# Four more graphs take their attention probabilities through DRAM, and all five engines' orders of calls are new

## The chip, the cores and the metric

One Trainium2 chip, all 8 cores, one launch. Each core works alone on 8 of the 64 graphs. The metric is the device time of the slowest core in microseconds.

## What is computed

Each graph has 128 nodes of 384 features, with an adjacency matrix `adj` of 128x128. Four blocks follow one another, each with a residual and a layer norm; cut to its core:

```python
def reference(x, adj, ...):        # x (64, 128, 384), adj (64, 128, 128), f32
    x = _layernorm(x + _L0_gnn_ref(x, adj, ...))   # attention, 12 heads of 32, masked by adj
    x = _layernorm(x + _L1_gnn_ref(x, adj, ...))   # 2 layers: softmax(h h^T) * adj, three linears, norm
    x = _layernorm(x + _L2_gnn_ref(x, adj, ...))   # attention, 12 heads, bias 2 * adj, output projection
    x = _layernorm(x + _L3_gnn_ref(x, adj, ...))   # 2 layers: exp(left/right scores) * adj, linear, norm
    return x

# attention in blocks 0 and 2, per graph and head
scores = einsum('bqhd,bkhd->bhqk', q, k) * scale + bias
p = softmax(scores, axis=-1)
out = einsum('bhqk,bkhd->bqhd', p, v)
```

## The kernel before

A core takes its 8 graphs as 4 pairs. A call such as `heads_product(k, g)` names pair k and graph g (0 or 1) of the pair; k from 0 to 3 is block 0 and k from 4 to 7 is block 2, for the pairs 0 to 3 again. Blocks 1 and 3 have calls like `linear(k, s, g, r)` and `left_right(k, s, i)`, s being their layer. All blocks of all pairs are interleaved: block 2 of pair 3 (k = 7) runs beside block 3 of pair 0 (called with k = 4).

Every product with weights is done by `split_matmul` (lines 98 to 106) as three matmuls, since each factor is kept as a high and a low part (fp32r): lines 102, 103 and 104. A weight comes in over DMA as `raw`; ACT makes its high part (`split_high`) and DVE its low part (`split_low`, line 1760).

Attention of one graph, for the calls that the change touches:

- PE makes the scores of 12 heads (`head_scores`, line 654). DVE takes them out of PSUM with the edge bias and the negative maximum (`score_max`, line 1813), four heads to a call, into the tile `scores`.
- ACT does the exponentials into the tile `probs` with the row sums (`exponentials`, line 1282). For the first call of a graph it waits for the `heads_product` of the pair before, since that one reads `probs`.
- In block 2, DVE makes `largest` (line 1827) and the row scale (`heads_inverse`, lines 1843 and 1849), and POOL multiplies the probabilities by it, four heads to an instruction (`scale_probs`, line 2797).
- The product with the values needs the probabilities with the keys on the partitions. A usual graph has 12 transposes on PE (`transpose_probs`, line 665, four to a call) into PSUM and three copies back into `probs` by ACT (`probs_out`, line 1290).
- A graph in the list `EXCHANGED` (line 319; before: all four graphs of k = 2 and 3) goes another way: DVE transposes the whole tile in blocks of 32x32 from `probs` into `scores` (`turn_probs`, line 1838), SP stores `scores` to a tensor in DRAM (`part_probs`, line 509) and loads it back with the blocks in their places by four DMAs (`join_probs`, line 517). `scores`, `probs` and the instructions on them have for such a graph the columns in another order (`blocks`, `head_of`). The next `score_max` of that graph number waits for the store.
- PE multiplies (`heads_product`, line 682), for an exchanged graph after a wait for its four loads.

Each engine runs its instructions in the order in which its program calls them, and these orders are written out by hand as long lists of calls: `load_and_store` for SP, which issues all DMAs, `tensor_program`, `scalar_program`, `vector_program` and `gpsimd_program`. Semaphores tie the engines together, and whatever waits holds up all that stands behind it on its engine. PE further waits for a bank of PSUM to be read out before it writes it again (`banks.claim`).

Of the kernel before, what the change touches and what calls it, by code (L numbers as in the profile page):

```python
# [318 lines left out]
EXCHANGED = [(2, 0), (2, 1), (3, 0), (3, 1)]  # L319
# [3 lines left out]
def exchanges(k, g):  # L323

    return sum(1 for n in EXCHANGED if n[1] == g and n[0] <= k)

# [119 lines left out]
def load_and_store(sp, core, a, out, spare):  # L446
# [80 lines left out]
    load_first(1)  # L527
    load_first(2)
    load_first(3)
# [4 lines left out]
    load_adj(0, 0, 2)  # L534
    load_x(3, 4, 8)
    load_adj(1, 2, 8)
    load_v_bias(0)
    load_matrix(3)
    load_rows1(0)
    load_rows1(1)  # L540
    load_adjT(0)
    load_matrix(4)
# [3 lines left out]
    load_v_bias(1)  # L546
    part_probs(2, 0)
    load_adjT(1)
    join_probs(2, 0)
    load_o_bias()  # L550
    part_probs(2, 1)
    load_matrix(8)
    join_probs(2, 1)
# [3 lines left out]
    join_probs(3, 1)  # L557
    load_matrix(10)
    load_matrix(9)
# [28 lines left out]
def tensor_program(pe, core):  # L588
# [269 lines left out]
    transpose_probs(0, 0, 0)  # L858
    project_k(1, 1)
    project_k(1, 2)  # L860
    transpose_probs(0, 0, 1)
    transpose_probs(0, 0, 2)
    project_q(1, 0)
    project_q(1, 1)
    project_q(1, 2)
    transpose_probs(0, 1, 0)
    heads_product(0, 0)
    transpose_probs(0, 1, 1)
    transpose_probs(0, 1, 2)
    turn_heads(0, 0)  # L870
# [13 lines left out]
    project_q(2, 1)  # L884
    transpose_probs(1, 0, 0)
    project_k(2, 2)
    transpose_probs(1, 0, 1)
    transpose_probs(1, 0, 2)
    project_v(2, 0)
# [3 lines left out]
    transpose_probs(1, 1, 1)  # L893
    turn_heads(1, 0)
    transpose_h(0, 0, 1)
    linear(0, 0, 0, 0)
    project_v(2, 1)
    transpose_x(3, 0)
# [3 lines left out]
    project_k(3, 0)  # L902
    project_k(3, 1)
    head_scores(2, 1)
    project_q(3, 0)
    project_q(3, 1)
    transpose_probs(1, 1, 2)
    project_k(3, 2)
    heads_product(1, 1)
    similarity(0, 0, 1)  # L910
    turn_heads(1, 1)
    project_v(3, 0)
# [5 lines left out]
    linear(0, 0, 1, 1)  # L918
    transpose_delta(0, 0, 1)
    transpose_h(1, 0, 1)  # L920
    linear(0, 0, 1, 2)
    similarity(1, 0, 0)
    heads_product(2, 0)
    project_q(3, 2)
# [4 lines left out]
    linear(1, 0, 0, 2)  # L929
    similarity(1, 0, 1)  # L930
    transpose_h(0, 1, 0)
    head_scores(3, 0)
    linear(1, 0, 1, 0)
    transpose_delta(1, 0, 0)
    project_v(3, 1)
    context(1, 0, 0)
    heads_product(2, 1)
    linear(0, 1, 0, 0)
    linear(1, 0, 1, 1)
    transpose_h(0, 1, 1)  # L940
    linear(0, 1, 0, 1)
    transpose_h(2, 0, 0)
    turn_heads(2, 1)
    linear(1, 0, 1, 2)
    similarity(2, 0, 0)
    transpose_delta(1, 0, 1)
    linear(0, 1, 0, 2)
    similarity(0, 1, 0)
    linear(2, 0, 0, 0)
    context(1, 0, 1)  # L950
    linear(2, 0, 0, 1)
    transpose_delta(0, 1, 0)
    heads_product(3, 0)
    similarity(0, 1, 1)
    transpose_delta(2, 0, 0)
    turn_heads(3, 0)
    linear(0, 1, 1, 0)
    linear(0, 1, 1, 1)
    transpose_h(2, 0, 1)
    context(0, 1, 0)  # L960
# [3 lines left out]
    context(2, 0, 0)  # L964
    head_scores(3, 1)
    transpose_h(1, 1, 0)
    linear(2, 0, 1, 0)
    similarity(3, 0, 0)
    transpose_delta(0, 1, 1)
    linear(0, 1, 1, 2)  # L970
    linear(1, 1, 0, 0)
    context(0, 1, 1)
    transpose_delta(2, 0, 1)
    similarity(1, 1, 0)
    linear(2, 0, 1, 1)
    linear(2, 0, 1, 2)
    linear(1, 1, 0, 1)
    linear(1, 1, 0, 2)
    transpose_h(1, 1, 1)
    context(2, 0, 1)  # L980
    similarity(1, 1, 1)
    transpose_delta(3, 0, 0)
    linear(3, 0, 0, 0)
# [3 lines left out]
    turn_heads(3, 1)  # L987
    linear(1, 1, 1, 0)
    linear(1, 1, 1, 1)
    transpose_delta(1, 1, 0)  # L990
    transpose_h(2, 1, 0)
# [6 lines left out]
    transpose_delta(1, 1, 1)  # L998
# [4 lines left out]
    transpose_x(4, 1)  # L1003
    linear(2, 1, 0, 0)
    context(3, 0, 1)
    linear(2, 1, 0, 1)
    transpose_h(2, 1, 1)
    transpose_h(3, 1, 0)
    context(1, 1, 1)
    linear(2, 1, 0, 2)  # L1010
    similarity(2, 1, 0)
    project_k(4, 0)
    project_k(4, 1)
    project_k(4, 2)
    project_q(4, 0)
    project_q(4, 1)
# [2118 lines left out]
```

## Time and profile before

| | us |
|---|---|
| runs, median (least to greatest) | 404.94 (403.75 to 421.58) |
| the profiled execution | 404.32 |
| its span on the slowest core (core 2) | 402.6 |
| spans of the other cores | 399.8 to 401.5 |
| PE busy | 382.0 (95%) |
| DVE busy | 300.3 (75%) |
| ACT busy | 226.8 (56%) |
| POOL busy | 205.3 (51%) |
| DMA moved | 26.04 MB, mean 65 GB/s |

Busy time is that of core 2. Matmuls overlap, so the distance of their starts, and not their own length, is what one costs. A weight load (PEld) runs beside the matmuls. In the chain of waits each piece is time that the end was waiting for.

### The profile page before, as it was taken

Reading aid. Unit: us, or ns where it says so; the run is one execution under the profiler, and the core shown is the slowest. Engines: PE = TensorE matmul, PEld = TensorE weight load, DVE = VectorE, ACT = ScalarE, POOL = GpSimd, SP = SyncE. Lnnn points to the kernel's source line nnn. Section 1 sums busy time; section 2 is a strip of 40 time slices with the busy share of each in tenths; the row PEclk is TensorE's granted clock in tenths of the full one; section 3 lists DMA queues with packets and bytes.
Section 4 is the critical chain, followed back from the end, with each engine's and each line's share of the span. In section 5 each row is a group of like instructions: output and inputs, shape, how many; then the busy total and the mean of one; then the engine's idle time right before and its main releaser. Section 6 shows DMA issues by size and latency. Waiting matters only on the chain. (4 is left out here: it accounts for less than half of the span.)

```text
span 402.6 us, 9282 instructions; the slowest of 8 cores (399.8 to 402.6 us)
## 1 busy us (share of the span) xinstructions
PE 382.0 (95%) x3129; PEld 351.3 (87%) x3129; DVE 300.3 (75%) x1076; ACT 226.8 (56%) x711; POOL 205.3 (51%) x303
## 2 busy tenths in 40 slices
PE   8989999999999999999989999999999999999980
PEld 7979999898989898899888989998989999999850
DVE  3473879689868878889998889857675645478686
ACT  4397987657227214423657977767964244443452
POOL 2303132266325767484677491634584543564885
PEclk9989999999999999999999999999999999999996
DMA  6975025624500450203002003080010000000012
GB/s 182 220 209 123 2 60 140 191 93 126 158 0 3 125 150 0 61 0 119 1 2 60 3 2 120 0 173 7 2 59 2 15 0 2 14 3 2 20 61 79
DMA packets 19254, 26.04 MB, mean 65 GB/s; under 512 B 1284, under 2 KB 18694, under 8 KB 19206
## 3 DMA queue, kind: packets, MB, share of 16 engines
q1 hardware_dynamic: 19200, 25.43, 23.4%
q8 instruction: 26, 0.43, 0.4%
q14 instruction: 22, 0.18, 0.2%
q10 hardware_dynamic: 6, 0.00, 0.0%
HBM read 20.71 MB, written 4.72 MB: 63 GB/s over the span
## 5 line engine op out<-in xcount | busy, mean ns | idle before, releaser
L1282 ACT ACTIVATE probs<-scores,neg_max 128x128 f32<-128x128 f32 x192 | 74.3, 393 | 10.5 <-DVE neg_max L1813 10.5
L102 PE MATMUL psum<-high,hT_low 128*128 128x384 f32 x192 | 68.8, 358 | 0.7 <-issue 0.6
L103 PE MATMUL psum<-low,hT_high 128*128 128x384 f32 x192 | 64.7, 337 | 0.0
L104 PE MATMUL psum<-high,hT_high 128*128 128x384 f32 x192 | 64.6, 337 | 0.0
L1813 DVE CUSTOM_DVE_ANT_0 scores<-psum,edge_bias 128x128 f32<-128x128 f32 x192 | 42.5, 286 | 6.7 <-POOL edge_bias L2780 2.7
L102 PE MATMUL psum<-xT_high,low 128*128 128x256 f32 x144 | 42.9, 298 | 1.1 <-DVE low L1754 0.6
L102 PE MATMUL psum<-hT_high,low 128*128 128x256 f32 x144 | 41.4, 288 | 0.8 <-ACT delta_T L1380 0.8
L104 PE MATMUL psum<-xT_high,high 128*128 128x256 f32 x144 | 40.8, 283 | 0.0
L103 PE MATMUL psum<-xT_low,high 128*128 128x256 f32 x144 | 40.8, 283 | 0.0
L104 PE MATMUL psum<-hT_high,high 128*128 128x256 f32 x144 | 40.6, 282 | 0.0
L103 PE MATMUL psum<-hT_low,high 128*128 128x256 f32 x144 | 40.5, 281 | 0.0
L102 PEld LDWEIGHTS psum<-high,hT_low 128*128 128x128 f32 x192 | 36.1, 188 | 2.8 <-issue 1.4
L2849 POOL TENSOR_TENSOR z<-z,gain 128x384 f32<-128x384 f32 x28 | 29.1, 1040 | 17.4 <-DVE z L1997 8.8
L1282 ACT ACTIVATION_READ_ACCUMULATOR probs<-scores,neg_max 128x1 f32 x192 | 37.0, 193 | 0.0
L103 PEld LDWEIGHTS psum<-low,hT_high 128*128 128x128 f32 x192 | 36.2, 189 | 0.8
L104 PEld LDWEIGHTS psum<-high,hT_high 128*128 128x128 f32 x192 | 36.1, 188 | 0.0
L2797 POOL TENSOR_TENSOR probs<-probs,row_scale 128x512 f32<-128x512 f32 x24 | 25.6, 1083 | 17.8 <-DVE row_scale L1849 17.8
L1313 ACT ACTIVATE x<-y,y_shift,y_rstd 128x384 f32<-128x384 f32 x30 | 20.8, 704 | 21.2 <-POOL y_shift L2822 21.2
L2854 POOL TENSOR_TENSOR z<-z,shift 128x384 f32<-128x384 f32 x28 | 31.7, 1139 | 1.0
L2815 POOL TENSOR_TENSOR y_vareps<-y_meanvar,ln_eps 128x1 f32<-128x1 f32 x32 | 8.4, 263 | 44.5 <-DVE y_meanvar L1907 44.3
L1971 DVE TENSOR_TENSOR linear<-psum,bias 128x384 f32<-128x384 f32 x48 | 25.4, 546 | 6.6 <-PE psum L104 6.4
L102 PEld LDWEIGHTS psum<-xT_high,low 128*128 128x128 f32 x144 | 27.7, 192 | 2.9 <-issue 1.2
(157 smaller groups left out, 1104.7 us busy)
## 6 DMA issues: line engine op xcount, KB each, us to landing
exchanged_probs<-scores SPq DMA_DIRECT2D x4, 768.0 KB, 3.3
probs<-exchanged_probs SPq DMA_DIRECT2D x16, 192.0 KB, 4.3
out_dram<-x SPq DMA_DIRECT2D x8, 192.0 KB, 1.9
raw<-in_L_gnn_WlT_dram SPq DMA_DIRECT2D x2, 576.0 KB, 10.7
raw<-in_L_gnn_WsT_dram SPq DMA_DIRECT2D x2, 576.0 KB, 7.9
raw<-in_L_gnn_WrT_dram SPq DMA_DIRECT2D x2, 576.0 KB, 4.4
raw<-in_L_gnn_W_leftT_dram SPq DMA_DIRECT2D x2, 576.0 KB, 4.2
raw<-in_L_gnn_W_rightT_dram SPq DMA_DIRECT2D x2, 576.0 KB, 4.4
```

The lines of the kernel that those rows point to most:

```text
L102: pe.matmul(out, sl, mh, start=(i == 0), stop=False)
L103: pe.matmul(out, sh, ml, start=False, stop=False)
L104: last = pe.matmul(out, sh, mh, start=False, stop=(i == n - 1))
L1282: ins = act.activation(head_of(core.probs, k, g, pos), head_of(core.scores, k, g, pos), ACT.Exp, scale=-1.0, bias=core.neg_max[:, g, pos:p ...
L1313: act.activation(core.x[:, j % (2 * PAIRS), :], y_place(core, j), ACT.Identity, scale=core.y_rstd[:, g:g + 1], bias=core.y_shift[:, g:g + ...
L1813: dve.tensor_tensor_reduce(out=head_of(core.scores, k, g, pos), in0=like_head(ps[:, i, c * P:(c + 1) * P], k, g), in1=like_head(core.edge_ ...
L1971: dve.tensor_tensor(core.linear[:, s, r, :], ps[:, bank_linear(k, s, g, r), 0:D], core.bias[:, s, r, :], ALU.add).then_inc(core.l1_lin_rea ...
L2797: pool.tensor_tensor(four, four, scales, ALU.mult).then_inc(core.probs_scaled, 1)
L2815: chain.done(pool.tensor_tensor(core.y_vareps[:, one], core.y_meanvar[:, g, 1:2], core.ln_eps[:, 0:1], ALU.add), ("vareps", j))
L2849: chain.done(pool.tensor_tensor(core.z[:, s, g, :], core.z[:, s, g, :], core.gain[:, s, :], ALU.mult), ("gain", k, s, g))
L2854: pool.tensor_tensor(core.z[:, s, g, :], core.z[:, s, g, :], core.shift[:, s, :], ALU.add).then_inc(core.z_ready[s], 1)
```

## The change

The list of exchanged graphs gains the four graphs of k = 6 and 7, block 2 of pairs 2 and 3:

```diff
-EXCHANGED = [(2, 0), (2, 1), (3, 0), (3, 1)]
+EXCHANGED = [(2, 0), (2, 1), (3, 0), (3, 1), (6, 0), (6, 1), (7, 0), (7, 1)]
```

For these graphs 12 calls of `transpose_probs` and 12 of `probs_out` go, and 4 `turn_probs`, 4 `part_probs` and 4 `join_probs` come, in this order on SP:

```diff
@@ load_and_store
+    load_adjT(1)
     load_matrix(12)
     load_matrix(14)
+    load_rows3(0)
+    load_rows3(1)
     load_matrix(16)
     load_matrix(15)
+    part_probs(6, 0)
+    join_probs(6, 0)
+    part_probs(6, 1)
     load_matrix(17)
-    load_rows3(0)
-    load_rows3(1)
+    join_probs(6, 1)
+    part_probs(7, 0)
+    join_probs(7, 0)
+    part_probs(7, 1)
+    join_probs(7, 1)
     load_matrix(18)
```

`load_rows3(s)` loads bias, gain and shift of block 3's layer s; matrices 13 and 16 to 18 are block 3's. The orders of calls of all five engines are new besides: most calls move by a few places. `join_probs(2, 1)` now stands ahead of `load_matrix(8)`. On PE `heads_product(7, 1)` stands behind `left_right(6, 0, 0)`, where before it was ahead of `left_right(4, 1, 0)`. The file is 12 lines shorter, so a line has a lower number from there on (`turn_probs` is line 1822, `largest` 1811); in `tensor_program` it is 8 higher (`heads_product` is line 690).

On PE, at `heads_product` of (6,0), which is the row with `probs,v`; L809 is a transpose for block 3 and L722 one for the next layer's input. Before:

```order
L104 MATMUL psum<-high,hT_high 128x384
L682 MATMUL psum<-probs,v 32x128 x12
L809 MATMUL psum<-ident,delta 128x128
L722 MATMUL psum<-ident,x 128x128 x6
L809 MATMUL psum<-ident,delta 128x128
L665 MATMUL psum<-ident,probs 128x128 x12
L102 MATMUL psum<-high,xT_low 128x384
L103 MATMUL psum<-low,xT_high 128x384
L104 MATMUL psum<-high,xT_high 128x384
```

After:

```order
L104 MATMUL psum<-mT_high,hT_high 128x256
L730 MATMUL psum<-ident,x 128x128 x6
L690 MATMUL psum<-probs,v 32x128 x12
L817 MATMUL psum<-ident,delta 128x128
L102 MATMUL psum<-high,xT_low 128x384
L103 MATMUL psum<-low,xT_high 128x384
L104 MATMUL psum<-high,xT_high 128x384
```

The row of twelve transposes, those of (6,1), is gone, and the two of `transpose_h` have come ahead of the product (L722 is L730 after).

On SP, the first DMAs of the program. `raw` from Wq and Wk are the weights of the first queries and keys, 128 columns each. Before:

```order
L481 DMA x<-in_x_dram 128x384 x2
L478 DMA raw<-in_L_gnn_Wq_dram 128x3x128 x3
L478 DMA raw<-in_L_gnn_Wk_dram 128x3x128 x3
L465 DMA linear<-in_L_gnn_Wv_dram 128x3x384
L481 DMA x<-in_x_dram 128x2x384
L484 DMA adj<-in_adj_dram 128x2x128
L481 DMA x<-in_x_dram 128x4x384
L484 DMA adj<-in_adj_dram 128x6x128
L468 DMA v_bias<-in_L_gnn_bv_dram 128x384
```

After:

```order
L481 DMA x<-in_x_dram 128x384 x2
L478 DMA raw<-in_L_gnn_Wq_dram 128x3x128 x2
L478 DMA raw<-in_L_gnn_Wk_dram 128x3x128
L478 DMA raw<-in_L_gnn_Wq_dram 128x3x128
L484 DMA adj<-in_adj_dram 128x2x128
L478 DMA raw<-in_L_gnn_Wk_dram 128x3x128 x2
L465 DMA linear<-in_L_gnn_Wv_dram 128x3x384
L481 DMA x<-in_x_dram 128x2x384
L468 DMA v_bias<-in_L_gnn_bv_dram 128x384
```

The adjacency of the first two graphs has moved from behind the values' weights and the `x` of pair 1 to a place among the weights of queries and keys.

On DVE, ahead of and at the row scale of (6,1) in the later half of the program. L1813 is `score_max`, L1788 the copy of keys, L1827 `largest`, L1885 to L1907 a residual and its norm. Before:

```order
L1813 ISA neg_max 128x1
L1788 COPY kT<-psum 128x256 x2
L1827 TENSOR_REDUCE abs_max<-scores 128x12
L1885 TENSOR_TENSOR y<-psum,y 128x384
L1900 BN_STATS y_stats<-y 128x6
L1907 BN_AGGR y_meanvar<-y_stats 128x2
L1843 RECIPROCAL row_inv<-row_sum 128x12
L1849 SCALAR_TENSOR_TENSOR row_scale<-abs_max,row_inv 128x12
L1760 TENSOR_TENSOR low<-raw,high 128x1152
```

After (L1797, L1772, L1811, L1869 and L1884 are those lines, L1993 the low part of `left_right`'s result, which before was L2009 and stood 22 rows ahead):

```order
L1797 ISA neg_max 128x1
L1772 COPY kT<-psum 128x256
L1822 STREAM_TRANSPOSE scores<-probs 128x1536
L1993 TENSOR_TENSOR mT_low<-psum,mT_high 128x2x2x128
L1811 TENSOR_REDUCE abs_max<-scores 128x12
L1772 COPY kT<-psum 128x256 x2
L1827 RECIPROCAL row_inv<-row_sum 128x12
L1833 SCALAR_TENSOR_TENSOR row_scale<-abs_max,row_inv 128x12
L1869 TENSOR_TENSOR y<-psum,y 128x384
L1884 BN_STATS y_stats<-y 128x6 x2
L1744 TENSOR_TENSOR low<-raw,high 128x1152
```

The transpose of (6,0), which waits for POOL's three scales, stands ahead of the low part of `left_right(4, 0, 0)` and of all that follows.

## Rows read from the trace of the kernel before

**Rows 1.** the cores: span of each and its mean granted clock

```profile
core 2: 402.6 us, clock 0.988
...
core 5: 401.5 us, clock 0.987
```

**Rows 2.** stretch of core 2: length, busy (instructions) of PE, PEld, DVE, ACT, POOL; clock

```profile
30.00:390.00 360.00, 355.12 (x2932) 327.01 (x2930) 277.37 (x982) 207.16 (x651) 191.45 (x269) 1.00 0.19 52
```

**Rows 3.** chain that ended last, 263 to 299 us: start, us, engine, tile, line, instructions

```profile
263.70 1.31 PE psum L665 x12
...
281.91 0.59 PE psum L665 x4
...
292.65 0.87 PE psum L665 x8
...
296.95 1.02 PE psum L665 x8
...
297.98 0.66 PE psum L665 x4
```

**Rows 4.** instructions of a line: least/median/greatest ns, first and last start

```profile
L1290 ACT ACTIVATE probs<-psum x36: 570/596/619, 29.0 to 298.7; 128x512 f32<-128x512 f32 x36
...
L2797 POOL TENSOR_TENSOR probs<-probs,row_scale x24: 1033/1040/2088, 204.2 to 296.9; 128x512 f32<-128x512 f32 x24
```

**Rows 5.** timeline of DVE and SP at one exchange; DMA issues, median us to landing

```profile
99.89 1.76 DVE L1838 STREAM_TRANSPOSE scores<-probs 128x1536 f32<-128x1536 f32 x1
...
101.68 0.34 SPq L509 DMA_DIRECT2D exchanged_probs<-scores  x1
...
104.99 1.73 SPq L517 DMA_DIRECT2D probs<-exchanged_probs  x4
...
probs<-exchanged_probs SPq DMA_DIRECT2D x16, 192.0 KB, 4.3
```

**Rows 6.** timeline of DVE and POOL where a weight split meets a scale

```profile
291.73 1.35 DVE L1760 TENSOR_TENSOR low<-raw,high 128x1152 fp32r<-128x1152 f32 x1
...
291.89 2.09 POOL L2797 TENSOR_TENSOR probs<-probs,row_scale 128x512 f32<-128x512 f32 x1 [1.99 <-DVE row_scale L1849]
```

**Rows 7.** timeline: head_scores(6,0) on PE, the row scale of (6,0) on DVE

```profile
239.93 0.95 PE L654 MATMUL psum<-kT,qT 32*128 32x128 f32 x24
...
252.78 0.17 DVE L1849 SCALAR_TENSOR_TENSOR row_scale<-abs_max,row_inv 128x12 f32<-128x12 f32 x1
```

**Rows 8.** chain that ended last: pieces of PE's other work

```profile
286.12 0.12 PE psum L104
...
299.46 0.17 PE psum L103
...
275.02 0.88 PE psum L654 x24
...
275.90 1.49 PE psum L817 x4
```

**Rows 9.** timeline of ACT: first and last of eight exponentials

```profile
283.03 0.39 ACT L1282 ACTIVATE probs<-scores,neg_max 128x128 f32<-128x128 f32 x1
...
285.72 0.40 ACT L1282 ACTIVATE probs<-scores,neg_max 128x128 f32<-128x128 f32 x1
```

**Rows 10.** the start: timeline of POOL and PE; stretches of core 2; of core 0

```profile
15.91 1.68 POOL L2775 TENSOR_TENSOR edge_bias<-adj,minus_beta 128x256 f32<-128x256 f32 x1 [12.76 <-DMA adj<-in_adj_dram]
...
22.37 0.95 PE L654 MATMUL psum<-kT,qT 32*128 32x128 f32 x24 [1.48 <-DVE neg_max L1813]
...
24.00:26.00 2.00, 2.00 (x12) 2.00 (x12) 1.54 (x16) 2.00 (x13) 0.00 (x0) 0.52 1.00 237
...
20.00:30.00 10.00, 8.10 (x71) 7.69 (x70) 6.99 (x52) 9.39 (x44) 0.14 (x1) 0.83 0.77 212
...
20.00:30.00 10.00, 9.44 (x97) 9.08 (x95) 5.43 (x34) 9.68 (x45) 2.43 (x3) 1.00 0.97 213
```

**Rows 11.** waits: us in total, times, longest

```profile
POOL linear L2861 <- DMA shift<-in_L_gnn_ln_b_dram: 7.7, 1, 7.7
```

More of the change, by code:

```diff
@@ L902, in tensor_program @@
     project_k(3, 0)
+    head_scores(2, 1)
     project_k(3, 1)
-    head_scores(2, 1)
     project_q(3, 0)
+    transpose_probs(1, 1, 2)
     project_q(3, 1)
-    transpose_probs(1, 1, 2)
+    heads_product(1, 1)
     project_k(3, 2)
-    heads_product(1, 1)
+    turn_heads(1, 1)
     similarity(0, 0, 1)
-    turn_heads(1, 1)
-    project_v(3, 0)
     transpose_delta(0, 0, 0)
@@ L1008, in tensor_program @@
     transpose_h(3, 1, 0)
+    context(3, 0, 1)
+    linear(2, 1, 0, 2)
     context(1, 1, 1)
-    linear(2, 1, 0, 2)
-    similarity(2, 1, 0)
     project_k(4, 0)
@@ L1034, in tensor_program @@
     linear(3, 1, 0, 2)
-    project_v(4, 1)
+    linear(3, 1, 1, 0)
+    similarity(3, 1, 1)
     context(3, 1, 0)
-    linear(3, 1, 1, 0)
     linear(3, 1, 1, 1)
@@ L1166, in tensor_program @@
     left_right(5, 1, 0)
+    left_right(5, 1, 1)
     transpose_delta3(6, 0, 1)
-    left_right(5, 1, 1)
     left_right(5, 1, 2)
@@ L1426, in scalar_program @@
     exponentials(0, 1, 2)
+    probs_out(0, 1, 0)
+    heads_copy(0, 0)
     q_out(1, 0)
@@ L1435, in scalar_program @@
     heads_copy(0, 1)
+    split_high(4)
     normalise(0)
@@ L1555, in scalar_program @@
     probs_out(4, 0, 2)
+    normalise(12)
+    exponentials(4, 1, 2)
+    out_high(4, 0)
     q_out(5, 2)
-    out_high(4, 0)
-    split_high(13)
-    split_high(14)
     normalise(13)
-    normalise(14)
     probs_out(4, 1, 0)
@@ L1597, in scalar_program @@
     exponentials(6, 1, 1)
+    exponentials(6, 1, 2)
     q_out(7, 0)
@@ L2176, in vector_program @@
     score_max(2, 1, 2)
+    score_max(2, 1, 3)
+    y_aggregate(2)
+    turn_probs(2, 0)
+    v_out(2, 1)
     k_out(3, 0)
     k_out(3, 1)
-    score_max(2, 1, 3)
-    turn_probs(2, 0)
-    v_out(2, 1)
     heads(1, 1)
@@ L2284, in vector_program @@
     score_max(3, 1, 2)
+    denominator(2, 0, 0)
     score_max(3, 1, 3)
+    linear_out(2, 0, 1, 0)
+    z_stats(0, 1, 0)
+    join(2, 0, 0)
+    exp_bias(2, 0, 1)
+    turn_probs(3, 1)
+    deltas(2, 0, 1)
+    denominator(0, 1, 1)
+    linear_out(0, 1, 1, 2)
+    masked_delta(0, 1, 1)
+    heads_inverse(3, 1)
+    linear_out(2, 0, 1, 1)
+    z_stats(2, 0, 0)
+    masked_delta(2, 0, 1)
+    z_variance(2, 0, 0)
+    join(0, 1, 1)
     z_variance(0, 1, 0)
+    z_stats(0, 1, 1)
     maxima(3, 0, 0)
+    linear_out(2, 0, 1, 2)
     exp_bias(3, 0, 0)
-    linear_out(2, 0, 1, 0)
-    denominator(2, 0, 1)
-    masked_delta(0, 1, 1)
-    z_stats(2, 0, 0)
-    linear_out(0, 1, 1, 2)
-    centre(1, 0, 1)
-    denominator(0, 1, 1)
-    z_variance(2, 0, 0)
-    turn_probs(3, 1)
-    centre(2, 0, 0)
-    masked_delta(2, 0, 1)
-    centre(0, 1, 0)
+    linear_out(1, 1, 0, 0)
+    z_variance(0, 1, 1)
+    centre(2, 0, 0)
+    linear_out(1, 1, 0, 1)
+    linear_out(1, 1, 0, 2)
+    centre(0, 1, 0)
+    denominator(2, 0, 1)
+    join(2, 0, 1)
     deltas(3, 0, 0)
@@ L2542, in vector_program @@
     score_max(7, 1, 2)
+    context_stats(4, 0, 0)
     heads_inverse(7, 0)
+    context_variance(4, 0, 0)
+    denominator3(4, 0, 1)
+    v_out(7, 0)
     score_max(7, 1, 3)
-    denominator3(4, 0, 0)
+    norm_scale3(4, 0, 0)
     context_stats(4, 0, 1)
-    context_stats(4, 0, 0)
-    context_variance(4, 0, 0)
+    m_low(5, 0, 0)
     context_variance(4, 0, 1)
-    m_low(5, 0, 0)
+    turn_probs(7, 0)
+    norm_scale3(4, 0, 1)
     add_residual(20)
-    norm_scale3(4, 0, 0)
-    norm_scale3(4, 0, 1)
+    largest(7, 1)
     y_stats(20)
```

1011 lines of the change are left out of this document (485 added, 526 removed).

## The prediction

> **What bounds the kernel now.** I read the spans of the cores first. The time is that of the slowest core, core 2 with 402.6 us, and core 5 follows with 401.5 [rows 1]; the other six end between 399.8 and 400.7. The profiled execution took 404.32 us, so 1.72 us lie around the span of core 2. It is the middle one of four times, 0.62 us under the median of the three runs (404.94).
>
> The stretches of core 2 come next. From 30 to 390 us TensorE (PE) is busy in 355.12 of 360 us at the full granted clock; DVE has 277.37 us, ACT 207.16 and POOL 191.45 [rows 2]. So PE's own work sets the time in this stretch, and what other engines do costs time only where it makes PE wait. Those waits are 4.9 us altogether. The last 12.6 us are the layer norms of the last graphs, which the change leaves in their order.
>
> The chain of waits, read through block 2's end (263 to 299 us), is unbroken PE work, and the transposes of probabilities stand in it as pieces of their own [rows 3]: each piece taken out brings the rest forward, as long as the engines that feed PE keep up.
>
> **What is removed.** For the graphs (6,0), (6,1), (7,0), (7,1) the 48 transposes go. Their pieces in the chain are 1.31, 0.59, 0.87, 1.02 and 0.66 us [rows 3], and one more of twelve like the first: 1.31 x 2 + 0.59 + 0.87 + 1.02 + 0.66 = 5.76 us. By the rate of the first piece, 1.31 / 12 = 0.109 us, 48 of them are 5.24 us; the rest are short restarts of PE around the small pieces, which may come back around other work. I take 5.5, bounds 5.2 and 5.8. ACT loses 12 copies of 0.59 us, 7.1 us; it is not the bound, so this alone is worth nothing. It makes ACT earlier with the exponentials.
>
> **What is added.** Four `turn_probs` on DVE, 1.76 us each [rows 5], 7.0 us on an engine that idles about 83 of 360 us [rows 2]. Four DMAs out and sixteen in on SP's queue, about which PE knows nothing until `heads_product` waits for the last. Price of one exchange, from block 1: the transpose at 99.89 takes 1.76 us; the DMA out is issued at 101.68 and the first DMA in, which waits for its landing, at 104.99, so 3.3 us; the four issues take 1.73 us, the last starting some 1.3 us after the first; and a DMA in lands 4.3 us after its issue, in the median [rows 5]. Sum 1.76 + 3.3 + 1.3 + 4.3 = 10.7 us.
>
> Before it stand the scales on POOL, three of 1.04 us [rows 4]. In the block layout of the exchanged graphs neither these nor `largest` was ever run in this trace. Bounds: a scale 1.04 us as now, or 2.09 as in the one row that was held up [rows 4, 6], so 3.1 to 6.3 us a graph. The elements and the partitions are the same and only the strides differ, so I take 3.1. Nothing but the exchange's own chain and POOL's next work sees it.
>
> **Does the exchange lie beside PE's work?** There are two kinds of chain.
>
> For the first graph, from the start of `head_scores(6,0)`, now at 239.93 us, its row scale is ready at 252.95 us [rows 7]. With the scales and the exchange the chain has 13.0 + 3.1 + 10.7 = 26.8 us. PE's work between the same two calls in the new order is 45 split matmuls of 384 columns (0.17 to 0.18 us), 126 of 256 columns (0.12), three `head_scores` (0.88 each), 24 transposes (0.11) and another `heads_product` of 24 matmuls, which I take at the 0.88 us of the 24 of `head_scores` [rows 3, 8]: 7.9 + 15.1 + 2.6 + 2.6 + 0.9 = 29.1 us. Slack 2.3 us. The same count for (6,1) gives 28.8 us of PE work and about 2 us of slack.
>
> For (7,0) the chain starts at `heads_product(6,0)`, because the exponentials of (7,0) overwrite the probabilities that it reads. It is 0.9 us for the product, 12 exponentials, which are eight in 283.03 to 286.12 us, so 0.385 us each and 4.6 in all [rows 9], about 0.5 for the row scale, 3.1 for the scales, 10.7 for the exchange: 19.8 us. Between the two products PE has 54 matmuls of 384 columns, 72 of 256, `head_scores(7,1)`, two products, two contexts of half of 1.49 us each [rows 8] and eight transposes: 9.5 + 8.6 + 0.9 + 1.8 + 1.5 + 0.9 = 23.2 us. Slack 3.4 us less whatever the semaphores and the other work of ACT, DVE and POOL put between the steps, which I take as 1 to 2 us. For (7,1) PE has over 5 us more, so it is safe.
>
> So all four exchanges just fit, the first three by 1 to 3 us. DVE runs in order, and behind each `turn_probs`, which waits for POOL's scales, stands work that PE wants soon: the split of `left_right(4,0,0)` behind turn (6,0), that of `left_right(4,0,2)` behind (6,1). In the order of before that split stood 23 rows ahead. I put 0.5 us on these new waits of PE; bounds 0 and 4 x 3.1 = 12.4 us, where every scale takes 2.09.
>
> **What is moved at the start.** Core 2 is late from the beginning. Its `adj` load came in only for POOL to start the edge bias at 15.91 us, PE then stood 1.48 us before 22.37, and its granted clock was 0.52 of full, half speed, from 24 to 26 us [rows 10]. In 20 to 30 us PE was busy 8.10 us with 71 matmuls, against 9.44 us with 97 on core 0 [rows 10]. The change issues this load ahead of the last two keys' weights, the values' weights and a load of `x`. If that cures it, core 2 falls in with the others (402.6 to about 400.4), and the slowest is core 5, whose 401.5 us do not come from this. So the time gains 402.6 - 401.5 = 1.1 us, not 2.2. Bounds 0 and 2.2. The moved load puts 131 KB ahead of the keys' weights, for which PE comes soon; at the 237 GB/s of that time [rows 10] that is 0.55 us for them, which I count in the 0.5 above.
>
> **What is moved in the middle.** The gains and biases of block 3 are loaded ahead of three weight matrices instead of behind them. Before, POOL stood 7.7 us for the last of them [rows 11], and PE then waited for the linear layer behind it. `join_probs(2,1)` is issued ahead of a weight load, not behind. All other calls are moved by a few places, without a price of their own. Of the 4.9 us of waits I let 1.0 go; bounds 0 and 4.
>
> **Sum** against the profiled span: 402.6 - 5.5 - 1.1 - 1.0 + 0.5 = 395.5 us; with the 1.72 us around it 397.2 us, 0.981 of the median before (404.94).
>
> **A rule against the trace.** At 291.73 us DVE splits a weight, with two inputs in SBUF, and the POOL scale that starts beside it takes 2.09 us instead of 1.04 [rows 6, 4]. Each exchanged graph now has its scales in the chain that PE waits for, so such a meeting costs 1.05 us of slack each time. In the new order of DVE one weight split stands right behind the row scale of (6,1), whose slack falls to about 1 us by it, two behind that of (7,1), where over 5 us are to spare, and none behind those of (6,0) and (7,0). The Trainium skill, SBUF — State Buffer, section "SBUF: two separate sides", says that DVE and GpSimd share one pair of ports, that a DVE operation in a two-port mode or with two SBUF inputs takes it for its whole length, and that the loser is blocked fully; the trace agrees with 2.09 against 1.04 us.
>
> **The rivals.**
> First: the new order also fills most of the waits. The 4.9 us in 30 to 390 us are single waits of about 1 us, which an order can avoid. With 3.5 to 4.5 us gone instead of 1.0 and nothing new, the time is 393.5 us. For it speaks that all orders were changed together, so that each engine's calls suit the others; against it, that several of the waits hang on chains of layer norm that keep their length.
>
> Second: the exchanges come late. The slacks of the first three are 1 to 3 us, my chain lengths are medians, and a DMA in that met a weight load would land later; the load of matrix 17 now stands between the DMA out and the DMAs in of (6,1). Being late is passed on from pair 6 to pair 7, since exponentials wait for the product. With 3.3 us of new waits in all, not 0.5, the time is 400 us.
>
> Third, on the other side: slower than before. If the scales take 2.09 us in the block layout, each chain is 3.1 us longer and the first three miss their slack by 1 to 2 us; these waits come where DVE's row of work stands behind `turn_probs`, so `left_right`, `scores3` and the contexts are late with them. It decides from new waits of 8 us together (397.2 + 7.7 = 404.9 us); half clock after long waits of PE, as at 24 us, would help it there. I give 407 us. Against it: the 2.09 us in the trace have their cause in the DVE row beside them [rows 6].
>
> Fourth: the four transposes of DVE hold POOL up as the weight split does, each for its 1.76 us, 7.0 us in all [rows 5]. POOL has idle time, so only norm chains of blocks 2 and 3 would feel it, by some 1.5 us: 398.7 us. By the rule of the Trainium skill's page named above this would be so if the transpose ran in a two-port mode, which no row here tells.
>
> That the transposes were hidden before, so that the change brings nothing, is excluded by their pieces in the chain.
>
> **How the numbers follow.** Sum as worked out (395.5 to 399 us) 0.46; first rival 0.26; second 0.17; third 0.06; fourth 0.05. The range reaches from the first rival with its own spread to the second with its, 392.5 to 402.5; the third is left out. About 2% is what a measurement of this kernel can tell from no change, here 396.8 and 413.0 us. Faster by over 2%: the first rival and four tenths of the likeliest case, 0.44. Slower by over 2% needs 16 us of new waits: 0.03. Within 2%: 0.53.
>
> **What would show it.** In the profile of after: 96 transposes of probabilities, not 144, and PE's matmul count in 30 to 390 us down; no waits of PE above 1 us at the four late products, and the DMAs out and in of block 2 as in block 1; scales of exchanged graphs at 1.04 us; core 2 within 0.5 us of its neighbours and full clock from 20 to 30 us; POOL's wait for the gains gone. Wrong would be: PE waits at `heads_product(6,0)`, (6,1) or (7,0), or more busy time of PE than 355.12 less 5.5 for the same stretch of work; a new slowest core above 400; or the middle's waits grown, not shrunk.

## The result, and the profile after

| | before | after |
|---|---|---|
| median of 7 runs | 404.94 us | 402.32 us |
| ratio, 95% interval | 1 | 0.9952 (0.9929 to 0.9974) |
| span of the slowest core in its profile | 402.6 us (core 2) | 400.2 us (core 0) |
| median span of the eight cores | 400.4 us | 398.3 us |

Both medians take in slower executions too, two of seven before and three of seven after, in which cores of one die had a lower granted clock; the ratio compares the others alone.

The time fell by 0.5%, clear of noise, where 1.9% was forecast: 402.3 us is still inside the stated range (392.5 to 402.5), at its very end, but the gain is a quarter of the one forecast. Two later measurements of the changed kernel gave 0.9956 (0.9929 to 0.9983) and 0.9945 (0.9924 to 0.9967).

The cores of the changed kernel (span and mean granted clock; compare [rows 1]):

```profile
core 0: 400.2 us, clock 0.989
core 1: 397.4 us, clock 0.992
core 2: 397.9 us, clock 0.991
core 3: 399.4 us, clock 0.988
```

Core 2, the slowest before, has come down by 4.7 us, but cores 0 and 3 have taken its place.

The stretch from 30 to 390 us of core 0, with the columns of [rows 2]:

```profile
30.00:390.00 360.00, 350.06 (x2868) 320.64 (x2866) 291.29 (x990) 201.06 (x639) 197.12 (x269) 1.00 0.27 71
```

PE is 5.06 us less busy than in [rows 2], which is core 2 of the kernel before, and stands idle 9.9 us instead of 4.9 (1.3 us of it because its work ends at 388.7 us now). DVE is 13.9 us busier. Four transposes of 1.77 us explain 7.1; in the rest the same instructions as before take longer, of which more below.

Single operations of core 1, least, median and greatest ns (compare [rows 4] and the first of [rows 5]):

```profile
L673 PE MATMUL psum<-ident,probs x96: 270/272/331, 25.9 to 242.6; 128*128 128x128 f32 x96
L2785 POOL TENSOR_TENSOR probs<-probs,row_scale x24: 1034/1041/2177, 203.5 to 289.2; 128x512 f32<-128x512 f32 x24
L1822 DVE STREAM_TRANSPOSE scores<-probs x8: 1746/1773/1779, 65.0 to 291.4; 128x1536 f32<-128x1536 f32 x8
```

The 48 transposes are gone from PE, and the scale in the block layout costs what it did (median 1.04 us). So the prices of the parts were right.

**Where the difference lies.** Every call can be found in the trace by its place in PE's order, and the time between two of them is the same on nearly all cores to 0.1 us. Medians over the eight cores, us:

| stretch | before | after | difference |
|---|---|---|---|
| start of `head_scores(1,0)` | 38.7 | 38.6 | -0.1 |
| from there to `head_scores(4,0)` (blocks 0 and 1) | 145.5 | 145.5 | 0.0 |
| to `head_scores(6,0)` | 53.3 | 54.1 | +0.8 |
| to `left_right(7,1,0)` (the exchanges are here) | 135.1 | 131.8 | -3.3 |
| to PE's last matmuls | 16.1 | 16.1 | 0.0 |
| from there to the end | 11.6 | 12.3 | +0.7 |

Here and below "PE's last matmuls" means the start of the last context: from `head_scores(1,0)` to there it is 349.9 us before and 347.4 in the changed kernel. Some of the expectations below give 350.8 and 347.0 for it, and 205.3 and 201.5 from `head_scores(4,0)` on where the table gives 204.4 and 202.0; the larger of each pair counts these matmuls too, and the smaller is that of core 1, whose end was shorter.

In every row the calls of PE are the same before and after, save that in the fourth 5.2 us of transposes are gone. That row is only 3.3 us shorter, so 1.9 us of new waits stand against them; PE's idle time in it grew from 1.3 to 2.9 us on core 2.

The waits of PE on core 2 from 262 to 330 us in the changed kernel (engine, line, for whom; total, times, longest):

```profile
PE psum L690 <- DVE u_parts L2006: 1.4, 2, 1.0
PE psum L102 <- DVE u_parts L2006: 0.4, 1, 0.4
```

L690 is `heads_product`. What it waits for is not the loads of its probabilities but `u_parts`, which is `masked_scores` on DVE: that empties the PSUM bank which the product takes next. Around the longer of these waits, on DVE, POOL and PE of core 2:

```profile
285.94 1.81 DVE L1744 TENSOR_TENSOR low<-raw,high 128x1152 fp32r<-128x1152 f32 x1
...
288.27 1.59 DVE L1744 TENSOR_TENSOR low<-raw,high 128x1152 fp32r<-128x1152 f32 x1
290.87 1.78 DVE L1822 STREAM_TRANSPOSE scores<-probs 128x1536 f32<-128x1536 f32 x1 [1.00 <-POOL probs L2785]
292.57 0.38 DVE L2006 TENSOR_TENSOR u_parts<-psum,edge 128x256 f32<-128x256 f32 x1
```

```profile
285.50 5.27 POOL L2785 TENSOR_TENSOR probs<-probs,row_scale 128x512 f32<-128x512 f32 x3
```

```profile
293.10 0.86 PE L690 MATMUL psum<-probs,v 128*32 128x128 f32 x24 [0.98 <-DVE u_parts L2006]
```

Read it backwards. PE starts `heads_product(7,0)` as soon as DVE's mask is through. The mask stands behind `turn_probs(7,1)`; that one waited 1.00 us for POOL; and POOL's three scales took 5.27 us instead of 3.1, because two of them ran beside DVE's weight splits (the two rows of L1744; that such a split is the cause is tested below, for another graph).

### The profile page after: what moved, and what is told of

Its sections match the earlier page's. It is cut to its first block and busy times, and to the rows that moved or that the text cites. A ratio compares the mean times of both kernels' runs of the same rounds, so it can differ in the third digit from the quotient of the medians.

```text
span 400.2 us, 9190 instructions; the slowest of 8 cores (397.4 to 400.2 us)
## 1 busy us (share of the span) xinstructions
PE 375.8 (94%) x3081; PEld 344.6 (86%) x3081; DVE 313.8 (78%) x1080; ACT 220.6 (55%) x699; POOL 209.4 (52%) x303
## 5 line engine op out<-in xcount | busy, mean ns | idle before, releaser
L102 PE MATMUL psum<-high,hT_low 128*128 128x384 f32 x192 | 70.0, 364 | 0.0
L1797 DVE CUSTOM_DVE_ANT_0 scores<-psum,edge_bias 128x128 f32<-128x128 f32 x192 | 42.7, 285 | 4.5 <-issue 3.8
L2837 POOL TENSOR_TENSOR z<-z,gain 128x384 f32<-128x384 f32 x28 | 30.0, 1072 | 26.8 <-DVE z L1981 18.2
L103 PE MATMUL psum<-hT_low,high 128*128 128x256 f32 x144 | 40.5, 281 | 0.0
L2785 POOL TENSOR_TENSOR probs<-probs,row_scale 128x512 f32<-128x512 f32 x24 | 29.0, 1229 | 20.9 <-DVE row_scale L1833 20.8
L2842 POOL TENSOR_TENSOR z<-z,shift 128x384 f32<-128x384 f32 x28 | 29.3, 1052 | 0.9
L102 PEld LDWEIGHTS psum<-hT_high,low 128*128 128x128 f32 x144 | 27.1, 188 | 2.7 <-DVE hT_low L1987 1.2
L1309 ACT ACTIVATE x<-y,y_shift,y_rstd 128x384 f32<-128x384 f32 x30 | 20.9, 706 | 14.8 <-POOL y_shift L2810 14.8
L2803 POOL TENSOR_TENSOR y_vareps<-y_meanvar,ln_eps 128x1 f32<-128x1 f32 x32 | 6.7, 209 | 41.3 <-DVE y_meanvar L1891 41.2
```

The lines of the kernel that those rows point to most:

```text
L102: pe.matmul(out, sl, mh, start=(i == 0), stop=False)
L103: pe.matmul(out, sh, ml, start=False, stop=False)
L1309: act.activation(core.x[:, j % (2 * PAIRS), :], y_place(core, j), ACT.Identity, scale=core.y_rstd[:, g:g + 1], bias=core.y_shift[:, g:g + ...
L1797: dve.tensor_tensor_reduce(out=head_of(core.scores, k, g, pos), in0=like_head(ps[:, i, c * P:(c + 1) * P], k, g), in1=like_head(core.edge_ ...
L2785: pool.tensor_tensor(four, four, scales, ALU.mult).then_inc(core.probs_scaled, 1)
L2803: chain.done(pool.tensor_tensor(core.y_vareps[:, one], core.y_meanvar[:, g, 1:2], core.ln_eps[:, 0:1], ALU.add), ("vareps", j))
```

## The experiments

**The exchange alone.** The kernel before, with the list of four more graphs, the three kinds of new calls put in, and five scales on POOL drawn together:

```diff
-EXCHANGED = [(2, 0), (2, 1), (3, 0), (3, 1)]
+EXCHANGED = [(2, 0), (2, 1), (3, 0), (3, 1), (6, 0), (6, 1), (7, 0), (7, 1)]
@@ load_and_store
     load_matrix(15)
+    part_probs(6, 0)
+    join_probs(6, 0)
+    part_probs(6, 1)
     load_matrix(17)
     load_rows3(0)
     load_rows3(1)
+    join_probs(6, 1)
```

> The kernel before with only the four exchanges of block 2; all other calls keep the order of before, save five scales on POOL and the places of the new calls, without which it would stand still for ever. Theory A (the loss sits in the new order: PE in the changed kernel waits for PSUM banks that DVE frees late, because of where calls were put): PE's stretch from head_scores(4,0) to its last matmul, 205.3 us before and 201.5 us in the changed kernel, comes out at 201.5 us or less, with waits at other places than there. Rival B (the exchange itself brings the new waits, whatever the order: four transposes of 1.8 us on DVE and chains of 27 us that overrun): 202 to 204 us, with waits of 1 us or more at the four late heads_product. The start is that of before, so the slowest core is as late as in before, and the time of the launch is 400.5 to 402.5 us.

Measured: ratio 1.056 (1.052 to 1.060). From `head_scores(1,0)` to PE's last matmuls 372.4 us, 22.5 more than before and 25 more than in the changed kernel. PE's waits on core 1, 240 to 325 us, POOL's from 262 to 290, and SP's issues:

```profile
PE psum L825 <- issue: 7.1, 1, 7.1
PE psum L690 <- issue: 4.7, 1, 4.7
PE psum L102 <- DVE mT_low L1993: 2.5, 1, 2.5
```

```profile
POOL linear L2849 <- DMA shift<-in_L_gnn_ln_b_dram: 19.4, 1, 19.4
```

```profile
265.97 0.34 SPq L509 DMA_DIRECT2D exchanged_probs<-scores  x1
266.36 0.43 SPq L465 DMA_DIRECT2D raw<-in_L_gnn_W_rightT_dram  x1
266.92 0.91 SPq L468 DMA_DIRECT2D bias<-in_L_gnn_b_lin_dram  x1
...
270.23 3.04 SPq L468 DMA_DIRECT2D shift<-in_L_gnn_ln_b_dram  x1
273.31 5.56 SPq L517 DMA_DIRECT2D probs<-exchanged_probs  x4
```

From `head_scores(4,0)` on it is 226.9 us, so theory A fell, and B was far too mild. The exchange does bring waits, at places that depend on the order: `part_probs(6,1)` waits on SP for its transpose, and behind it the gains and biases of block 3 go out only at 267 to 270 us. POOL stands 19.4 us for the last of them before it can add the linear layer's bias, and the context (L825) behind that waits 7.1 us. The loads of (6,1) follow on SP, their issues stretched from 1.7 to 5.6 us, and their product waits.

Not all of the 22.5 us are waits. PE's granted clock, full in this stretch in the kernels before and after, fell to half four times here, on core 1 at 268.0, 281.7, 309.0 and 315.8 us, each time behind or amid waits of PE. That makes 20.4 us at half clock, in which PE was busy for 15.7; matmuls of 384 columns stood 0.32 us apart there instead of 0.17. By that some 8 us of the loss are the clock's (an estimate from these figures), and the rest are the waits.

The changed kernel, with `load_rows3` ahead of both exchanges, has neither POOL's wait nor the 7.1 us behind it. So that move looks like what makes the exchange bearable, and no gain of 1 us as I had priced it; no run moved it alone.

**The order alone.** The changed kernel with the old list, and the 48 transposes and 12 copies put into PE's and ACT's new order where they stood before, as near as the new order allows.

> The changed kernel with the old list of exchanged graphs: its order of all calls, but the 48 transposes and 12 copies back in PE's and ACT's order, and no exchange in block 2. The transposes add 5.2 us of PE work. Theory A (the new order carries waits of its own): the stretch from head_scores(4,0) to PE's last matmul is 201.5 + 5.2 = 206.7 us or more, that is slower than the 205.3 us of before, and the launch takes 405 to 408 us. Rival B (the exchange brings the waits, the order is as good as before or better): 203.5 to 205.3 us and a launch of 402 to 404.5 us.

Measured: 1.014 (1.011 to 1.017); 355.8 us from `head_scores(1,0)` to PE's last matmuls, 5.9 more than before. That is theory A, and more than it said. Neither half of the change is any good alone. With transposes in the new order PE waits 1.7 us in one place for scores to be read out of PSUM and 0.9 for a copy. From this an order's own part can't be read: with the exchange in both it is worth 25 us, the half clock included, and it costs 6 without. One part can be told apart: from `head_scores(4,0)` to `head_scores(6,0)` this run takes 54.1 us, as the changed kernel does, so the 0.8 us lost there are the order's and not the exchange's.

**The start as before.**

```diff
@@ load_and_store
-    load_first(3)
     load_first(2)
-    load_adj(0, 0, 2)
+    load_first(3)
     load_first(5)
     load_first(4)
     load_matrix(2)
     load_x(2, 2, 4)
-    load_v_bias(0)
+    load_adj(0, 0, 2)
     load_x(3, 4, 8)
     load_adj(1, 2, 8)
+    load_v_bias(0)
```

> The changed kernel with the loads of the start in the order of before (adj behind the weights and x). My prediction's step: core 2 lost 2.2 us for its adj load, which the new order cures, so here the slowest core is again 2 us over the median of the cores, and the launch is 1 us slower than the changed kernel. Rival: the slowest core of an execution is late for whatever load of the first 15 us happened to land late on it, in either order; then the excess of the slowest core over the median is 1.5 to 2.2 us in both, and the launch takes the same time within 0.3 us.

Measured: 1.009 (1.005 to 1.012), so 1.3% slower than the changed kernel. `head_scores(1,0)` begins at 39.2 to 47.9 us on the eight cores, and behind it everything is as in the changed kernel (347.4 us). Both theories were wrong about its size. On core 1, DVE and PE:

```profile
26.92 0.56 DVE L1781 TENSOR_TENSOR v<-psum,v_bias 128x384 f32<-128x384 f32 x1 [6.50 <-DMA v_bias<-in_L_gnn_bv_dram]
```

```profile
28.25 1.66 PE L662 MATMUL psum<-kT,qT 32*128 32x128 f32 x24 [6.01 <-DVE neg_max L1797]
```

The new order of DVE has `v_out(0,0)` ahead of the last `score_max(0,0)`, so the values' bias must be there early. DVE waited for it on all eight cores, 0.8 to 6.5 us, and most on the cores that were latest. PE's granted clock then fell too: on core 1 it was 0.50 from 28 to 32 us and 0.67 from 32 to 36, and the core began `head_scores(1,0)` 9.2 us late, not 6.5. The new load order, in its place of `v_bias`, repairs what DVE's order has made urgent. (The run moved `adj` too; its share was not measured by itself.)

**The kernel before once more**, for its start.

> The kernel before once more, for the start of its eight cores. In its first profile seven cores began head_scores(1,0) at 38.1 to 40.1 us and core 2 at 41.2, where adj landed late. Theory A, my prediction's step (the place of the adj load makes a core late): again at least one core begins it 2 us after the median or later, and it is one whose adj landed late. Rival B (any load may be the late one): the late core is late by less than 1.5 us, or for the weights. Behind head_scores(1,0) all cores should take 350.8 us to PE's last matmul in either case, and the time is that of the kernel before within 0.4%.

Measured: 0.998 (0.995 to 1.002) of itself. The cores began `head_scores(1,0)` at 38.2 to 40.3 us; the slowest core was 1.0 us over the median, 401.8 against 400.8. Two more profiles of the changed kernel have starts of 38.2 to 40.5 and 38.1 to 40.8 us. The 2.5 us by which core 2 was late in the first profile did not come back. Nor is the new load order a gain at the start: over the executions on record that the ratios compare, 58 of the kernel before and 25 of the changed one, the slowest core was over the median core by 1.75 and 1.71 us in the mean. Which core it is changes from one execution to the next.

**The mask ahead of the transpose.**

```diff
@@ vector_program
+    masked_scores(5, 0, 0)
     turn_probs(7, 1)
-    masked_scores(5, 0, 0)
```

> The changed kernel with one call of DVE moved: masked_scores(5,0,0) stands ahead of turn_probs(7,1), not behind it. In the changed kernel PE waits about 1.3 us ahead of heads_product(7,0). Theory A: this is no wait for the probabilities but for the PSUM bank that scores3(5,0,0) filled and masked_scores(5,0,0) empties, and that call stands behind a transpose which waited for POOL. Then the wait falls under 0.3 us and PE's end comes 0.7 to 1.3 us earlier. Rival B (the exchange of (7,0) lands too late): the wait stays at 1.2 us.

Measured, on core 2, 285 to 300 us:

```profile
PE psum L102 <- DVE u_parts L2006: 0.7, 1, 0.7
PE psum L730 <- DVE y L1869: 0.3, 1, 0.3
```

The wait ahead of `heads_product(7,0)` is gone, so it was the bank, as theory A has it. But the first matmul of `left_right(4,1,0)` now waits 0.7 us, not 0.4, and a transpose 0.3: 347.0 us instead of 347.4 to PE's last matmuls. Of 1.0 us taken away, 0.4 was gained.

**More calls ahead of it**, in two steps: first `h_low3(4,1,0)` and `(4,1,1)` too, then `masked_scores(5,0,1)` as well. The second:

```diff
@@ vector_program
     split_low(17)
-    turn_probs(7, 1)
     masked_scores(5, 0, 0)
     add_residual(21)
     h_low3(4, 1, 0)
     h_low3(4, 1, 1)
     masked_scores(5, 0, 1)
+    turn_probs(7, 1)
```

> The changed kernel with turn_probs(7,1) on DVE put behind masked_scores(5,0,0), h_low3(4,1,0) and h_low3(4,1,1). Moving masked_scores alone took the wait of 1.25 us ahead of heads_product(7,0) away and all of it came back, ahead of left_right(4,1,0), which needs those two low parts. Theory A (what costs time is everything that stands behind the transpose on DVE, and the exchange of (7,1) has 3 to 5 us to spare): PE's stretch from head_scores(1,0) to its last matmul, 347.0 us, comes out 1.3 to 1.9 us shorter. Rival B (the exchange of (7,1) has no room): the gain comes back as a wait ahead of heads_product(7,1).

> The changed kernel with turn_probs(7,1) on DVE put behind masked_scores(5,0,1) too (and behind masked_scores(5,0,0) and the two h_low3, as in the run before). With only the first three ahead PE waited 1.34 us in front of left_right(4,1,0), for the PSUM bank that masked_scores(5,0,1) empties. Theory A (the transpose's place is the whole cause of these waits): the stretch from head_scores(1,0) to PE's last matmul falls from 347.4 us in the changed kernel to 345.6 to 346.0. Rival B (another limit stands behind it): 347.0 us, as in the two runs before.

Measured: with the first step 347.0 us again. The row of PE there, core 2:

```profile
294.80 0.36 PE L102 MATMUL psum<-hT_high,low 128*128 128x256 f32 x1 [1.04 <-DVE u_parts L2006]
```

It waits for another bank, which `masked_scores(5,0,1)` empties, and that still stood behind the transpose. With the second step this wait is gone too, and PE's waits from 262 to 330 us are

```profile
PE psum L690 <- DVE u_parts L2006: 0.4, 1, 0.4
PE psum L817 <- DVE delta L2021: 0.3, 1, 0.3
```

346.4 us, 1.0 less than the changed kernel, where A said 1.4 to 1.8. So the place of one transpose is the cause of 1.0 of the 1.9 us. The other 0.9 stay and are not explained by a run; among them are 0.66 us by starts at `heads_product(6,0)` and a wait of 0.3 us for POOL's scales ahead of the transposes of (5,1), which the kernel before does not have.

**A linear layer back between scores and product**: `linear3(4,0,1)` on PE behind `scores3(4,0,1)`, not ahead of `scores3(4,0,0)`.

> The changed kernel with linear3(4,0,1) on PE put between scores3(4,0,1) and the transposes ahead of heads_product(6,0), as it was before. Theory A (heads_product(6,0) waits for the bank of scores3(4,0,1), only 0.7 us of PE work after it): the wait of 0.66 us ahead of heads_product(6,0) goes, and PE's end comes 0.3 to 0.7 us earlier. Rival B (the probabilities of (6,0) land late): it stays.

Measured: PE's stretch from `head_scores(7,0)` to `heads_product(6,0)` is 15.0 us instead of 11.9, with waits for ACT (1.0 and 0.7), `neg_max` (0.7) and `mT_low` (0.3). The wait at the product is gone, so it too was for the bank, as A has it; but the stretch is 3.1 us longer, where A expected PE's end 0.3 to 0.7 us earlier. In the changed kernel's order the linear layer covers the arrival of what `scores3` and the transposes behind it need, such as the low part that stands behind `turn_probs(6,1)` on DVE. I read the wait of 0.66 us at the product as the price of that cover.

**The weight split away from the scales.**

```diff
@@ vector_program
-    split_low(13)
     y_aggregate(16)
     y_aggregate(17)
     largest(5, 1)
+    split_low(13)
```

> The changed kernel with split_low(13) on DVE moved back behind largest(5,1). In the changed kernel it runs beside the scales of graph (5,0) on POOL, three of which take 4.15 us, and PE waits 1.2 us for the third. Theory A (the weight split with two inputs in SBUF holds POOL up, one scale by 1.05 us): the three scales take 3.1 us, the wait ahead of transpose_probs(5,0,2) falls by 1.0 us, and PE's end comes 0.7 to 1.2 us earlier. Rival B (the scale is slow for another reason, such as the row scale coming late): the scales keep 4.15 us.

In the changed kernel, core 1, and in this one, core 3:

```profile
229.76 4.15 POOL L2785 TENSOR_TENSOR probs<-probs,row_scale 128x512 f32<-128x512 f32 x3 [0.99 <-DVE row_scale L1833]
```

```profile
228.75 3.04 POOL L2785 TENSOR_TENSOR probs<-probs,row_scale 128x512 f32<-128x512 f32 x3 [0.94 <-DVE row_scale L1833]
```

The scales fell to 3.04 us as A said, and PE's wait of 1.2 us for the third went. But a wait of 0.6 us for an ACT norm (`PE <- ACT x L1309`) took its place, one that stood there before the change too: from `head_scores(4,0)` to `head_scores(6,0)` 53.8 us, not 54.1. So the meeting with the split accounts for 0.3 of the 0.8 us lost in this stretch. A wait of 0.3 us (0.4 by starts) for the scales of (4,1), which the kernel before does not have, remained; no run was made for it. (This launch took 429.04 us with mean granted clocks of 0.87 to 0.94, so its time says nothing of the move; the stretches named are those of core 3, whose granted clock was full until 282 us.)

**The shift ahead of the small operation on POOL.**

```diff
@@ gpsimd_program
-    sigma(6, 1, 1)
     apply_shift(6, 1, 0)
+    sigma(6, 1, 1)
```

> The changed kernel with one call of POOL moved: apply_shift(6,1,0) stands ahead of sigma(6,1,1), as before. In the changed kernel the DVE addition joined_scores(7,1,1), with two inputs in SBUF, starts in the same moment as this shift and takes 1.15 us instead of 0.29, on seven of eight cores, and the time from left_right(7,1,0) to the end is 28.4 us instead of the 27.6 of before. Theory A (POOL and DVE block each other, and that is what made the tail longer): the shift ends 0.6 us sooner, the addition falls to 0.6 us, the tail to 27.8 to 28.0 us. Rival B (the tail is longer for other moves): 28.4 us as in the changed kernel.

The changed kernel on core 2, DVE's addition and POOL's shift:

```profile
382.43 1.15 DVE L2014 TENSOR_TENSOR u<-u_parts 128x128 f32<-128x128 f32 x1
```

```profile
382.43 1.00 POOL L2842 TENSOR_TENSOR z<-z,shift 128x384 f32<-128x384 f32 x1
```

With the shift 0.4 us sooner:

```profile
382.44 0.71 DVE L2014 TENSOR_TENSOR u<-u_parts 128x128 f32<-128x128 f32 x1
```

```profile
381.99 1.02 POOL L2842 TENSOR_TENSOR z<-z,shift 128x384 f32<-128x384 f32 x1
```

The shift began 0.44 us sooner and the addition shortened by the same 0.44 us; the time from `left_right(7,1,0)` to the end fell from 28.4 to 28.0 us. Theory A held. In the kernel before this time was 27.6, so about half of the 0.8 us is explained and the other half is not.

**The way in done twice**, for (6,0) and (6,1):

```diff
@@ join_probs
+        for n in range(2 if k == 6 else 1):
+            if n:
+                sp.wait_ge(core.probs_joined[g], 16 * HC * (joins(k, g) - 1))
             for b in range(HC):
```

> The changed kernel with the way in of graphs (6,0) and (6,1) done twice, one after the other, so that their probabilities come about 5.6 us later. By the trace of the changed kernel the loads of (6,0) land near 263 us against heads_product(6,0) at 269.0, and those of (6,1) near 273 against 278.1. Theory A (the DRAM trip has 5 us of slack): PE's end moves by less than 1.0 us in all. Rival B, my prediction's slack of 1 to 3 us: 2.5 to 4.5 us later at each of the two products, PE's end 3 to 6 us later.

Measured on core 0: 0.5 us more wait at `heads_product(6,0)`, 4.7 us at `heads_product(6,1)`, and 5.2 us later at PE's last matmuls, some of it because PE's granted clock was half for 3.4 us behind the longer wait. On cores 1 to 5 the first is 0 to 2.5 us. At the products it is not as either said; the end came as late as B had it. For the second the delay comes twice, since SP's wait for the repeated load also holds `part_probs(6,1)` back, so its own slack isn't told by this run.

The landings of the loads in the changed kernel tell all four. From the last one to the start of the product there were, on the eight cores, 5.2 to 6.0 us for (6,0), 2.5 to 3.6 for (6,1), 3.0 to 3.2 for (7,0) and 2.8 to 4.8 for (7,1). I had 2.3, about 2, some 2 and over 5.

**Three moves together, and the best version.** The first has the shift, `turn_probs(7,1)` behind `h_low3` and `joined_scores(4,0,0)` behind `masked_scores(4,0,1)`; the second `turn_probs(7,1)` behind both masks, the split and the shift.

> The changed kernel with both moves of the two runs beside it and joined_scores(4,0,0) put behind masked_scores(4,0,1), since heads_product(6,0) takes the PSUM bank that the latter empties. Theory A: 1.9 us for the transpose, 0.4 for the bank, 0.5 for the tail, 2 to 3 us less than the changed kernel, so 0.988 to 0.991 of the time before. Rival B (waits that are taken away come back elsewhere, as they did twice): within 1 us of the changed kernel.

> The same, with split_low(13) behind largest(5,1) and apply_shift(6,1,0) ahead of sigma(6,1,1) as in the two runs on them. Theory A: 1.6 us for the transpose, 0.2 for the split, 0.4 for the shift, 2.2 us less than the changed kernel: 0.989 to 0.991 of the time before. Rival B: within 1 us of the changed kernel, 0.993 or more.

> The changed kernel beside the run before, on the same chip, for a direct comparison: 0.995 to 0.996 of the time before by its two earlier measurements.

> The changed kernel once more, beside the others on this chip. Its ratio to the kernel before was 0.9952. If the excess of the slowest core over the median core is a matter of when the loads of the start land, it differs in place and size here, while the stretches behind head_scores(1,0) stay the same to 0.3 us on most cores: 347.0 us from there to PE's last matmul.

Measured: 0.9930 (0.9908 to 0.9953) for the three moves, beside 0.9956 for the changed kernel; 0.9915 (0.9885 to 0.9945) for the best, beside 0.9945 (0.9924 to 0.9967). The third move of the first set gave nothing. Both fall short of what A expected (0.988 to 0.991 and 0.989 to 0.991). The best version is ahead of both kernels by its middle value, but its interval overlaps that of the changed kernel. By stretches, the median core is 1.0 us ahead (397.3 against 398.3 to 398.6), less than the 2.2 us that A expected.

## Why the prediction was wrong, point by point

**Removed transposes: right.** 5.5 us of PE were forecast. 48 x 0.109 = 5.2 went, and the small restarts stayed.

**Prices of the exchange: right, and no product was late.** The scale in the block layout, the transpose and the DMA out cost what I had taken. On core 2 of the changed kernel the DMA out went at 253.38 us and the loads at 256.75, and the product came at 268.5. No late product waited for its loads in the changed kernel, though the slacks were not as I had them: 5.2 to 6.0 us for (6,0) and 2.8 to 4.8 for (7,1), the one that I had called the safest.

**New waits, "I put 0.5 us": wrong, 1.9.** The step that failed is the one on what stands behind `turn_probs` on DVE. I named the low parts of `left_right` behind turns (6,0) and (6,1) and stopped there. I had called (7,1) safe, since its exchange has over 5 us. But this transpose is the one that cost most: not by being late for PE, but by standing, until POOL is done, ahead of two masks that free PSUM banks. I had even counted the two weight splits behind the row scale of (7,1) and dismissed them because the exchange has the room. The room was that of the loads, not that of the masks. Moving the transpose gave back 1.0 of the 1.9 us; where the other 0.9 come from stays open.

**Moves in the middle, "I let 1.0 go": wrong.** Blocks 0 and 1 gave 0.0 with all their moves, `join_probs(2,1)` included. POOL's 7.7 us for the gains [rows 11] did go, but I had misread what hung on them: behind them PE stood only on cores 0 and 1 (0.8 and 0.6 us) and not on core 2, from which the row is; core 2's one wait of PE for POOL's linear layer, 0.7 us, is at 390.9 us, at the very end. From `head_scores(4,0)` to `head_scores(6,0)` 0.8 us were lost, 0.3 of them by a weight split that now meets the scales of (5,0), a collision I had weighed for the exchanged graphs only.

**The end, taken as unchanged: wrong by 0.7 us.** I looked at the order of the last norms, not at which operations of DVE and POOL fall into the same microsecond. That is shown for 0.4 of it.

**The start, 1.1 us: wrong.** The slowest core was over the median by 2.2 us in the profile before, 1.9 after, 1.0 in the repeat of the kernel before and 1.7 and 1.8 in those of the changed one. I read one execution's late core as a fault of the load order; over many executions the new one changes nothing (1.75 and 1.71 us). With the load order of before, the changed kernel is 1.3% slower, but for another load (`v_bias`), which its new order needs early.

**The sum.** For the median core I had 400.4 - 5.5 - 1.0 + 0.5 = 394.4 us and it is 398.3. The differences are 0.3 of the transposes, 1.0 of the middle, 0.8 of the stretch ahead of (6,0), 1.4 of the waits and 0.7 of the end, 4.2 in all, of which the start and rounding give back 0.3. Another 0.8 us is the slowest core's excess, 1.9 instead of 1.1.

**The rivals.** The first (most waits filled, 393.5 us) fell, as PE's idle time grew. The second (late exchanges, 400 us) came nearer in size than my sum, by another mechanism: no exchange was late. The third (scales of 2.09 us in the block layout) fell with their median of 1.04. The fourth, POOL locked out by the transposes, is refuted in its form: beside `turn_probs(7,1)` (290.87 to 292.65 us) a POOL addition of 128x384 took 1.00 us. The Trainium skill, SBUF — State Buffer, section "SBUF: two separate sides", has the pair of ports as a lock of DVE operations with two SBUF inputs against GpSimd, held by whoever starts first. The runs agree both ways: a POOL scale took 2.1 us instead of 1.04 beside a split, and DVE's addition 1.15 us instead of 0.29 beside a POOL shift. I had used the first direction alone.

## What to carry to other kernels

When an instruction that waits for a second engine is put into an engine's order, list all that stands behind it up to the next slack, and for each the PSUM bank or buffer it frees; slack of the inserted chain says nothing about them. A wait taken away is worth what is left when the next call has been looked at: here 1.2 us gave 0.3, 1.0 gave 0.4, and only with the second mask cleared too were 1.0 gained. And compare stretches between the same calls on every core before putting a core's lateness down to the code: one profile's slowest core may be slow by accident.

## What the runs showed of the hardware that was not expected

DVE can be the one that is blocked: an addition of 128x128 with both inputs in SBUF took 1.15 us when a POOL operation began in the same moment, and 0.71 us when that one began 0.44 us sooner. Both times it ended 0.14 to 0.15 us after the POOL operation, so it waits for the other's end. It is open which of two that begin together has to wait: seven of the eight cores of the changed kernel had the 1.15 us, but on core 1, where both began at 382.97 us, the addition took its usual 0.29 and the POOL shift 1.16 instead of 1.00.

Now and then a core loses about 1 us in the middle of a call for which nothing in the profile is to blame. On core 0 of the changed kernel 24 matmuls of one `head_scores(5,1)` fell apart, six at 225.92 us and the rest at 227.15:

```profile
227.15 0.82 PE L662 MATMUL psum<-kT,qT 32*128 32x128 f32 x18 [0.73 <-issue]
```

On core 1 all 24 ran in 0.95 us. In the stretch around it, from `head_scores(4,0)` to `head_scores(6,0)`, 10 of 104 cores were 0.6 us or more over the others in 13 profiles with the new order of PE, and none of 24 in three profiles with the old, which is too few to tell whether the order matters; whether each of the ten is such a stop was not looked at. As the time is that of the slowest core, such a stop counts more often than its share. Its cause stays open: no run was made for it.
